# Second mixture of experts with its second product turned round for 44 of 64 units

**Profile.** The page is one execution under the profiler, slowest core; times in us unless marked ns, Lnnn a source line. Parts: engine busy times, 40 slices in busy tenths (PEclk is TensorE's granted clock), DMA queues, the critical chain, the costliest instruction groups (busy, mean ns, idle before and its releaser), DMA issues.

```text
span 1158.3 us, 22537 instructions
## 1 busy us (share of the span) xinstructions
PE 1076.7 (93%) x7970; PEld 915.9 (79%) x7970; DVE 770.6 (67%) x2293; ACT 652.7 (56%) x1290; POOL 438.0 (38%) x479
## 2 busy tenths in 40 slices
PE   4899999995699999999999999999998789999996
PEld 3677777774699999998778878877887679999996
DVE  3777777772355545464788888888888765655544
ACT  3677777781234343554667667766775335354532
POOL 4455555552240331050563464465345251202000
PEclk9899999998699999999999999999999899999999
DMA  3200000001210000000000002000000020000000
GB/s 87 73 2 0 0 0 0 0 1 37 64 46 1 1 1 29 1 28 1 1 1 29 1 1 64 1 1 1 1 28 2 1 64 19 1 10 1 10 1 19
DMA packets 23641, 18.36 MB, mean 16 GB/s; under 512 B 3416, under 2 KB 22400, under 8 KB 23552
## 3 DMA queue, kind: packets, MB, share of 16 engines
q1 hardware_dynamic: 23552, 17.19, 5.0%
HBM read 16.13 MB, written 1.05 MB: 15 GB/s over the span
## 4 chain that ended last, share of the span: by engine, by line
PE 56%; DVE 8%; ACT 7%; issue 4%; POOL 1%; POOLq 0%; DVEq 0%; ACTq 0%
PE ps L598 18%; PE ps L588 5%; PE ps L590 5%; PE ps L589 5%; PE ps L1288 3%; PE ps L756 3%; PE ps L1289 3%; PE ps L1290 3%; DVE m_M L1495 2%; PE ps L1337 2%; PE ps L1264 2%; PE ps L1241 1%; ACT m_xn L1422 1%; ACT L1440 1%; ACT L1412 1%
## 5 line engine op out<-in xcount | busy, mean ns | idle before, releaser
L702 DVE SCALAR_TENSOR_TENSOR tokens_a<-ps,gates,tokens_a 128x128 f32<-128x128 f32 x512 | 144.1, 344 | 198.3 <-PE ps L598 197.7
L300 POOL TENSOR_TENSOR probs<-probs,rden 128x1024 f32<-128x1024 f32 x64 | 121.2, 1894 | 112.7 <-DVE rden L277 112.7
L458 POOL TENSOR_TENSOR norm<-norm,neg_half 128x4 f32<-128x4 f32 x28 | 28.5, 1016 | 314.4 <-DVE norm L454 314.4
L628 ACT ACTIVATE tokens_b<-ps,cols 128x512 f32<-128x512 f32 x128 | 81.0, 683 | 116.6 <-PE ps L590 116.5
L628 ACT ACTIVATE f_hidden<-ps,cols 128x512 f32<-128x512 f32 x128 | 80.9, 683 | 109.1 <-PE ps L590 109.0
L598 PEld LDWEIGHTS ps<-W,f_hidden 128*128 128x128 f32 x1024 | 123.8, 191 | 9.3 <-ACT f_hidden L628 4.4
L598 PEld LDWEIGHTS ps<-W,tokens_b 128*128 128x128 f32 x1024 | 124.1, 192 | 5.1
L598 PE MATMUL ps<-W,f_hidden 128*128 128x128 f32 x1024 | 124.5, 275 | 3.6 <-DVE tokens_a L702 3.6
L598 PE MATMUL ps<-W,tokens_b 128*128 128x128 f32 x1024 | 124.7, 275 | 0.0
L226 ACT ACTIVATE probs<-ps,nm 128x256 f32<-128x256 f32 x256 | 118.1, 481 | 9.3 <-DVE nm L267 9.2
L588 PE MATMUL ps<-high,W1h 128*128 128x512 f32 x256 | 112.4, 439 | 0.0
(11 more groups left out here) (246 smaller groups left out, 2505.9 us busy)
## 6 DMA issues: line engine op xcount, KB each, us to landing
W<-in_L_ffn_w_dram SPq DMA_DIRECT2D x64, 128.0 KB, 2.3
m_cw<-in_L_attn_conv_w_dram SPq DMA_DIRECT2D x4, 768.0 KB, 3.9
in_all<-in_L_attn_in_w_dram SPq DMA_DIRECT2D x1, 1288.0 KB, 7.8
x_all<-in_L_attn_X_dram SPq DMA_DIRECT2D x4, 256.0 KB, 3.9
out_dram<-x_all SPq DMA_DIRECT2D x3, 256.0 KB, 2.3
probs<-in_L_attn_Wq_dram SPq DMA_DIRECT2D x1, 512.0 KB, 5.0
Wpost<-in_L_attn_Wpost_dram SPq DMA_DIRECT2D x4, 128.0 KB, 5.1
out_all<-in_L_attn_out_w_dram SPq DMA_DIRECT2D x1, 512.0 KB, 9.3
```

The lines of the kernel that those rows point to most:

```text
L300: g.tensor_tensor(slot, slot, rden[:, j1 % 4, :].rearrange("p (w o) -> p w o", o=1).broadcast_to([P, W, 256]), ALU.mult).then_inc(s["n_rea ...
L628: last = a.activation(self.hidden[:, k % 2, h, :], self.H[:, (k + self.flip) % 2, h, :], self.func, bias=self.bias_of(n, h))
L702: last = v.scalar_tensor_tensor(out=acc[:, t, :], in0=self.Y[:, j % 2, t * P:(t + 1) * P], scalar=self.gates(of)[:, t, gate:gate + 1], in1 ...
```

**Timings so far.**

| what | value |
| --- | --- |
| time, median of 3 | 1160.22 us (1159.91 to 1160.32) |
| the profiled execution's own time | 1160.02 us |
| its span | 1158.3 us |
| TensorE busy in the span | 1076.7 us, 93% |
| VectorE, ScalarE, GpSimd busy | 770.6, 652.7, 438.0 us |
| from 1000 to 1070 us: TensorE, VectorE, ScalarE, GpSimd busy | 70.00, 41.94, 31.90, 11.22 us |
| second mixture, first to last output product | 929.6 to 1149 us |

**Reference program.**

```python
    def _L1_ffn_ref(x, g1, be1, mix_w, mix_b, g2, be2, router_w, w1, b1, w2, b2):
        import jax, jax.numpy as jnp
        import numpy as np
        TOP_K = 2
        EPS = 1e-05

        def layer_norm(x, g, b):
            mu = jnp.mean(x, axis=-1, keepdims=True)
            var = jnp.mean(jnp.square(x - mu), axis=-1, keepdims=True)
            return (x - mu) * jax.lax.rsqrt(var + EPS) * g + b
        res = x
        n = layer_norm(x, g1, be1)
        x = res + n + (n @ mix_w + mix_b)
        res = x
        n = layer_norm(x, g2, be2)
        B, S, D = n.shape
        E = w1.shape[0]
        flat = n.reshape(-1, D)
        probs = jax.nn.softmax(flat @ router_w, axis=-1)
        topw, topi = jax.lax.top_k(probs, TOP_K)
        combine = jnp.sum(jax.nn.one_hot(topi, E, dtype=flat.dtype) * topw[..., None], axis=1)
        h = jax.nn.silu(jnp.einsum('td,edf->tef', flat, w1) + b1)
        y = jnp.einsum('tef,efd->ted', h, w2) + b2
        out = jnp.einsum('te,ted->td', combine, y)
        return res + out.reshape(B, S, D)
    ...
    x = x + _layernorm(_L1_ffn_ref(_layernorm(x, axis=-1), ...), axis=-1)
```

**Change tried.** From unit 16 to unit 59 the second weights are the standing operand, split into rounded high and low parts, and the hidden values of 512 tokens move. The hidden values are first multiplied by the gates (VectorE), rounded (ScalarE), and the rest of the rounding is computed (GpSimd). The outputs of all units of a quarter are summed in one PSUM bank, transposed (tokens across columns), and turned back by four transposes. The gates are written to DRAM and read back as rows repeated over all partitions. The first quarter and the last four units keep the old form. TensorE runs the new second product three units behind the hidden products. The "ahead" steps from s = 5 on are moved one or two steps earlier.

```diff
+class GatedExperts(Experts):
+
+
+    AHEAD = 3
+
+    def __init__(self, mem, *args, **named):
+        super().__init__(mem, "f", *args, **named)
+        self.w2_split, self.mul_done, self.hi_done, self.lo_done, self.z_mm, self.z_sb, self.zT_mm, self.g_out = (
+            mem.sem("f_" + s) for s in ("w2_split", "mul", "hi", "lo", "z_mm", "z_sb", "zT_mm", "g_out"))
+        self.g_in = [mem.sem(f"f_g_in{u}") for u in range(4)]
+
+    def gated(self, k):
+        return 16 <= k < 60
+
+    def gates_out(self, sp, q, scratch):
+        mem = self.mem
+        sp.wait_ge(self.gT_sb, q + self.turn + 1)
+        sp.dma_start(scratch[q - 1], mem.gatesT[0:8, :]).then_inc(self.g_out, 16)
+        sp.wait_ge(self.g_out, 16 * q)
+        for e in range(8 if q < 3 else 6):
+            c = 8 * (q - 1) + e
+            wait(sp, self.mul_done, 2 * (c - 3))
+            sp.dma_start(mem.gate_rows[:, c % 4, :], scratch[q - 1, e:e + 1, :].broadcast_to([P, 512])).then_inc(self.g_in[c % 4], 16)
+
+    def split_out(self, g, n):
+        mem = self.mem
+        g.tensor_copy(mem.W2h[:, n, :, :], mem.W2[:, n, :, :]).then_inc(self.w2_split, 1)
+        g.wait_ge(self.w2_split, 2 * n + 1)
+        g.tensor_tensor(mem.W2l[:, n, :, :], mem.W2[:, n, :, :], mem.W2h[:, n, :, :].bitcast(F32),
+                        ALU.subtract).then_inc(self.w2_split, 1)
+
+    def pe_step(self, pe, q, n):
+        mem, k = self.mem, q * self.UNITS + n
+        if q < self.QUARTERS:
+            if q == 0:
+                pe.wait_ge(self.w_split, 2 * (n + 4 * self.turn) + 2)
+            if n == 0:
+                pe.wait_ge(self.low_sb, q + self.turn + 1)
+            wait(pe, self.h_sb, k - 1 + self.units)
+            if self.gated(k - 2):
+                pe.wait_ge(self.mul_done, k - 2 - 16 + 1)
+            for h in range(2):
+                half, out = slice(h * P, (h + 1) * P), self.H[:, (k + self.flip) % 2, h, :]
+                pe.matmul(out, mem.W1h[:, n, half], mem.xh[:, q % 2, :], start=True, stop=False)
+                pe.matmul(out, mem.W1l[:, n, half], mem.xh[:, q % 2, :], start=False, stop=False)
+                last = pe.matmul(out, mem.W1h[:, n, half], mem.xl[:, q % 2, :], start=False, stop=True)
+            last.then_inc(self.h_mm, 1)
+        if self.gated(k - self.AHEAD):
+            self.pe_sum(pe, k - self.AHEAD)
+        if k in (35, 51, 63):
+            self.pe_sum_across(pe, k // 16 - (k != 63))
+        if k and not self.gated(k - 1):
+            self.pe_plain(pe, k - 1)
+
+    def pe_sum(self, pe, j):
+        mem, q, unit, i = self.mem, j // 16, j % 16, j - 16
+        slot, z = i % 3, self.ps[:, 4 + (q + 1) % 2, :]
+        if unit == 0:
+            pe.wait_ge(self.gT_sb, q + self.turn + 1)
+            pe.wait_ge(self.acc_done, 16 + self.units)
+            wait(pe, self.z_sb, q - 2)
+            pe.matmul(z, self.b2, mem.gatesT[0:8, :], start=True, stop=False)
+        pe.wait_ge(self.lo_done, i + 1)
+        if q == 1:
+            pe.wait_ge(self.w2_split, 2 * unit + 2)
+        for h in range(2):
+            final = h == 1 and (unit == 15 or j == 59)
+            pe.matmul(z, mem.W2h[:, unit, h, :], mem.hh[:, slot, h, :], start=False, stop=False)
+            pe.matmul(z, mem.W2l[:, unit, h, :], mem.hh[:, slot, h, :], start=False, stop=False)
+            last = pe.matmul(z, mem.W2h[:, unit, h, :], mem.hl[:, slot, h, :], start=False, stop=final)
+        last.then_inc(self.z_mm, 1)
+
+    def pe_sum_across(self, pe, q):
+        pe.wait_ge(self.z_sb, q)
+        pe.wait_ge(self.logits_out, min(q + 2, 4) + self.turn)
+        for u in range(4):
+            last = pe.transpose(self.ps[:, 6, u * P:(u + 1) * P], self.mem.sumT[:, u * P:(u + 1) * P], self.mem.ident[:])
+        last.then_inc(self.zT_mm, 1)
+
+    def pe_plain(self, pe, j):
+        mem, unit = self.mem, j % 16
+        pe.wait_ge(self.h_sb, j + 1 + self.units)
+        if j < 16:
+            wait(pe, self.acc_done, j - 1 + self.units)
+            bank, opens, closes = j % 2, True, True
+        else:
+            bank, opens, closes = 1 if j < 62 else 0, j % 2 == 0, j % 2 == 1
+            if opens:
+                pe.wait_ge(self.z_sb, 2 if j < 62 else 3)
+        for t in range(4):
+            for h in range(2):
+                last = pe.matmul(self.Y[:, bank, t * P:(t + 1) * P], self.hidden[:, j % 2, h, t * P:(t + 1) * P],
+                                 mem.W2[:, unit, h, :], start=opens and t == 0 and h == 0, stop=closes and t == 3 and h == 1)
+        last.then_inc(self.y_mm, 1)
+
+    def act_step(self, a, q, n):
+        mem, k = self.mem, q * self.UNITS + n
+        a.wait_ge(self.h_mm, k + 1 + self.units)
+        H = self.H[:, (k + self.flip) % 2, :, :]
+        if not self.gated(k):
+            wait(a, self.y_mm, (k - 1 if k < 16 else k - 45) + self.units)
+        for h in range(2):
+            last = a.activation(H[:, h, :] if self.gated(k) else self.hidden[:, k % 2, h, :], H[:, h, :], self.func,
+                                bias=self.bias_of(n, h))
+        last.then_inc(self.h_sb, 1)
+        if self.gated(k - 1):
+            i = k - 1 - 16
+            a.wait_ge(self.mul_done, i + 1)
+            if i == 0:
+                a.wait_ge(self.w2_split, 24)
+                a.wait_ge(self.y_mm, 16 + self.units)
+            wait(a, self.z_mm, i - 2)
+            a.copy(mem.hh[:, i % 3, :, :], mem.hg[:, i % 3, :, :]).then_inc(self.hi_done, 1)
+        if k in (34, 50, 62):
+            q_of = k // 16 - (k != 62)
+            a.wait_ge(self.z_mm, min(16 * q_of, 44))
+            wait(a, self.zT_mm, q_of - 1)
+            a.copy(mem.sumT[:], self.ps[:, 4 + (q_of + 1) % 2, :]).then_inc(self.z_sb, 1)
+
+    def act_gates(self, a, q):
+        if q > 1:
+            a.wait_ge(self.g_out, 16 * (q - 1))
+            a.wait_ge(self.z_mm, 16 * (q - 2) + 1)
+        super().act_gates(a, q)
+
+    def vector_step(self, v, q, n):
+        mem, k = self.mem, q * self.UNITS + n
+        if 1 <= k <= 16:
+            self.vector_sum(v, k - 1, 16 if k == 16 else 0)
+        if k == 63:
+            self.vector_open(v, 3)
+            self.vector_sum(v, 61, 0)
+        if k == 64:
+            self.vector_sum(v, 63, 0)
+        if self.gated(k):
+            i = k - 16
+            v.wait_ge(self.h_sb, k + 1 + self.units)
+            v.wait_ge(self.g_in[i // 2 % 4], 16 * (i // 8 + 1))
+            wait(v, self.lo_done, i - 2)
+            v.tensor_tensor(mem.hg[:, i % 3, :, :], self.H[:, (k + self.flip) % 2, :, :],
+                            mem.gate_rows[:, i // 2 % 4, :].rearrange("p (o t) -> p o t", o=1).broadcast_to([P, 2, 512]),
+                            ALU.mult).then_inc(self.mul_done, 1)
+
+    def vector_sum(self, v, j, last_of):
+        q, unit, late = j // 16, j % 16, j >= 16
+        acc = self.quarter(self.acc, q)
+        v.wait_ge(self.y_mm, (j - 43 if late else j + 1) + self.units)
+        v.wait_ge(self.acc_ready, q + self.turn + 1)
+        wait(v, self.acc_done, (16 + (j - 61) // 2 if late else j) + self.units)
+        bank, gate = (1 if j < 62 else 0) if late else j % 2, unit // 2
+        for t in range(4):
+            last = v.scalar_tensor_tensor(out=acc[:, t, :], in0=self.Y[:, bank, t * P:(t + 1) * P],
+                                          scalar=self.gates(q)[:, t, gate:gate + 1], in1=acc[:, t, :],
+                                          op0=ALU.mult, op1=ALU.add)
+        last.then_inc(self.acc_done, 1)
+
+    def vector_open(self, v, q):
+        flat = [self.quarter(x, q).rearrange("p t d -> p (t d)") for x in (self.acc, self.rest)]
+        v.wait_ge(self.zT_mm, q)
+        v.tensor_tensor(flat[0], self.ps[:, 6, :], flat[1], ALU.add).then_inc(self.acc_ready, 1)
+
+    def pool_low(self, g, k):
+        mem, i = self.mem, k - 1 - 16
+        if self.gated(k - 1):
+            g.wait_ge(self.hi_done, i + 1)
+            wait(g, self.z_mm, i - 2)
+            g.tensor_tensor(mem.hl[:, i % 3, :, :], mem.hg[:, i % 3, :, :], mem.hh[:, i % 3, :, :].bitcast(F32),
+                            ALU.subtract).then_inc(self.lo_done, 1)
+
+
...
-    ex = Experts(mem, "f", 8, 2, False, None, w["b2_1"][:], w["router1"][:], ACT.Silu, bias_of, xm, into, hidden,
+    ex = GatedExperts(mem, 8, 2, False, None, w["b2_1"][:], w["router1"][:], ACT.Silu, bias_of, xm, into, hidden,
                  scaled=(at["g2"], at["be2"]), flip=1, like=before)
+    ex.rest = x2
...
+            ex.gates_out(sp, q + 1, scratch)
...
-            if s == 15:
+            if s == 13 and q == 0:
                 ex.pe_bias(pe, q)
...
+            if s == 4 and q in (1, 2):
+                ex.vector_open(v, q)
             if s == 6:
-                v.wait_ge(ex.acc_done, 16 * q + 16 + ex.units)
+                if q in (0, 3):
+                    v.wait_ge(ex.acc_done, (18 if q else 16) + ex.units)
+                else:
+                    v.wait_ge(ex.acc_ready, q + ex.turn + 1)
...
```

(79 more changed lines are left out.)

**Estimate beforehand.** The prediction took a ring of three slots through GpSimd, ScalarE and TensorE as the bound. Two middle quarters lose 3.5 us, filling the ring loses 2, the last quarter gains 3.5: +2 us, 1162 us, range 1147 to 1176.

**Outcome.** Run time went up by 3.4%.

| | before | after |
| --- | --- | --- |
| time, median | 1160.07 us (4 runs) | 1199.95 us (4 runs, 1198.1 to 1202.22) |
| span of the profiled execution | 1158.3 us | 1197.0 us |
| ratio | | 1.0343 (95% interval 1.0328 to 1.0358) |

What follows compares the result with a forecast made beforehand.

Steps and rivals of the forecast that it cites:

- TensorE's own work falls by about 17 us: Second mixture, units 16 to 59: output group of 1.78 us becomes six products, 1.38 us, saving 17.6 us over 44 units.
- GpSimd takes 2.38 us a unit and ScalarE 1.04 us for the rounding: Each gated unit: a GpSimd subtraction of 1024 columns was put at 2.38 us, a ScalarE rounding at 1.04 us.
- The ring of three slots: Gated units: subtraction, output, hidden products, activation, rounding and hand-overs, tied by three slots, take 8.3 us per three units, 2.78 each.
- side work: Other work in a quarter (GpSimd additions and powers, ScalarE table loads and copies, TensorE's own) stretches the ring by about 12 us.
- A middle quarter comes to 56.5 us: Second mixture: 16 x 2.78 + 12 = 56.5 us against 54.8 before; two such quarters lose 3.5 us.
- +2 us in all, 1162 us: Whole kernel: 2 us slower, 1162 us, range 1147 to 1176; chance of slower by over 0.2% 0.50.
- the last quarter: Last quarter of the second mixture: with little other work it gains about 3.5 us.

**Why the prediction was wrong.**

The main cause: while GpSimd runs a subtraction of 1024 columns in SBUF, the on-chip memory of the operands, most of VectorE's instructions that work in SBUF alone (normalisations, the low part, the router's small steps) do not finish before it ends. That this, and not GpSimd's time, costs the 40 us is shown by one run: with a GpSimd instruction of the same length in the subtraction's place, a power that touches 13 columns (called the stand-in below), the kernel took 1159.58 us instead of 1199.95, and four normalisations that had taken 5.17 us took 1.11. Order and waits were the same; one product of each half unit read the rounded high part instead of the low one, in the same shape. The reverse was run too: the kernel before, with such subtractions added that nobody waits for, went from 1160.05 to 1187.74 us, and of that the delay of GpSimd's other work is at most a small part, as VectorE waited only 2.2 us for it in the middle quarters.

The Trainium skill, "SBUF — State Buffer", section "Who interferes with whom", describes this: VectorE and GpSimd share a pair of ports, which VectorE needs for an instruction in a 2-port mode or with two SBUF inputs (the latter only beside a GpSimd instruction that reads SBUF), and whoever comes first has it "for the whole instruction; the other fully blocks". The traces agree where GpSimd's instruction is wide: `stage_a` normalisations of 0.34 us ended up to 2.38 us after their start, just behind the end of the subtraction. They agree on what is spared, too: VectorE's new product of hidden values and gates, which reads one operand from PSUM, kept its 1.22 us beside subtractions, and so did the statistics, with their one input from SBUF, at 0.28 us.

Point by point:

- *TensorE's own work falls by about 17 us (3.16 to 2.76 us a unit).* Right. The new products cost 0.23 us each on the chain, and with the stand-in quarters 1 and 2 (of 0 to 3) needed 96.5 us of TensorE instead of 110.2, 13.7 us less, with 29 of the 44 changed outputs in them.
- *GpSimd takes 2.38 us a unit and ScalarE 1.04 us for the rounding.* Right: 2384 and 1049 ns.
- *The ring of three slots needs 2.78 us a unit and stretches with side work; GpSimd's share is what hurts.* Too dear. With GpSimd's subtraction cut to 8 columns (0.2 us) the kernel took 1154.02 us, only 5.6 us less than with the stand-in of 2.4 us, and in the whole change TensorE waited just 2.6 us in all for the subtraction in quarters 1 to 3.
- *A middle quarter comes to 56.5 us.* This is the step that failed: 74.1 and 72.7 us. The sum added GpSimd's time to a ring and put VectorE at nothing, without a reason. VectorE was busy for 53.7 and 54.5 us in these quarters instead of 33.2, although its new instruction costs about the same as the four that it replaces (1.22 against 1.13 us). With the stand-in the quarters took 54.7 and 52.5 us, so even there the ring was over-priced by 2 to 4 us a quarter.
- *+2 us in all, 1162 us, with 1176 as the upper bound.* Wrong by 38 us. That the kernel with the stand-in lands at 1159.6, near the forecast, shows that this one missing term makes up the difference; in part it is luck, as smaller terms cancelled (middle quarters 5.8 us below the forecast in that run, the first quarter 3.5 us above the kernel before, where the forecast had left it alone, and the last quarter 0.4 us faster where it had 3.5).
- *A loss from TensorE's clock* was not in the sum. Of the 39.6 us that quarters 1 and 2 lose to the hold, 13.3 us are TensorE working slower: around each of its seven waits of 2.3 to 5.7 us in these quarters the granted clock fell to 0.50 (1.2 GHz for 2.4), products then cost 0.43 us instead of 0.23, and the granted clock of the two quarters is 0.86 and 0.88 instead of 1.00.

The missing term could be read from the kernel before. In its first quarter GpSimd splits weights in instructions of 256 columns, and four normalisations beside them took 2.36 us, where they take 1.1 us in the other quarters:

```profile
945.89 0.40 POOL L543 CAST W1h<-W 128x256 fp32r<-128x256 f32 x1
945.98 2.36 DVE L484 TENSOR_SCALAR stage_a<-x_all,norm 128x128 f32<-128x128 f32 x4 [0.74 <-POOL norm L478]
946.37 0.73 POOL L545 TENSOR_TENSOR W1l<-W,W1h 128x256 fp32r<-128x256 f32 x1
```

The earlier place of the next quarter's steps is a side matter: putting them back in the changed kernel gave 1196.33 us, 3.6 less, at the edge of the noise. What stays open: with the stand-in TensorE is still idle for 17.9 us from 930 us on, against 3.7 before, and two ends of that were found (3.3 us by the steps' place, 5.6 by GpSimd's time), each in a run of its own. The extra 3.5 us of the first quarter, where GpSimd also splits the second weights and a power that VectorE waits for queues behind those splits, was read from the trace and not tried; part of it may be chance, as the same quarter, still unchanged in the kernel before with subtractions added behind it, took 64.3 us against 62.6.

**What to carry to other kernels.**

Before work goes to an idle GpSimd, list what VectorE does in SBUF at the same time: here a row of short VectorE instructions took as long as the wide GpSimd instructions beside it, and whatever stood behind them in VectorE's queue was late too. An engine that is free by its busy share is not free if its instructions hold up another engine's; here 44 instructions of 2.4 us on an engine that was 38% busy cost 40 us. Look for one instruction with two durations in the profile before: it showed the hold on a smaller scale. When an engine is suspected of being too busy or of blocking another, put in an instruction of the same length that touches little memory: it keeps every queue and wait, and tells the two apart in one run. Cutting the wide instruction in two did not help (1199.53 us against 1199.95), as the other engine had several instructions in a row.

**What the runs showed of the hardware.**

- The hold does not follow from how long GpSimd is busy. Powers of 13 columns, 2.43 us long, held nothing: all sixteen `stage_a` normalisations of quarters 1 and 2 beside them took 0.34 us each, and router steps with two SBUF inputs their usual 0.18 to 0.22. In the same kernel an addition of 512 columns, right behind a power, held a router step for 1.23 us:

```profile
1027.63 2.43 POOL L894 TENSOR_TENSOR f_stand_in<-keep,neg_half 128x13 f32<-128x13 f32 x1 [1.23 <-ACT f_hh L840]
1030.03 1.29 POOL L1185 TENSOR_TENSOR x_all<-x_all,tokens_a 128x512 f32<-128x512 f32 x1
1030.13 1.23 DVE L676 TENSOR_TENSOR r_seen<-r_seen,r_equal 128x32 f32<-128x32 f32 x1
```

- Whether a power is harmless for its few columns or for its kind was not parted. By the Trainium skill, "SBUF — State Buffer", section "Who interferes with whom", whichever of the two comes first has the shared pair for its whole length; for subtractions and additions the traces agree, for these powers, which read SBUF as well, they do not, and the measurement decides.
- Narrow VectorE instructions are hit like wide ones: in the changed kernel one of 4 columns (`norm`, L454) took up to 0.99 us instead of 0.17, and a router step of 32 columns (`r_exp`) 2.39 us instead of 0.19.
- GpSimd's subtractions were not seen to lose: they took 2384 ns beside VectorE, and the one subtraction of this shape in the kernel before, at the start of the program, took 2383.
- When both have a row of instructions, they take turns: four normalisations beside four subtractions of 512 columns took 4.94 us, 1.3 us each.
